# A fused vision-transformer layer: order and buffers of the joined norm and router stage, and the first two tiles of the first expert step split in it

## The edit

The affinities get two PSUM banks instead of one, so that their transpose into a bank waits for the selection two steps back instead of the last one. Centring gets three banks instead of two. TensorE makes the logits of step k ahead of turning back the inverse roots of step k+2. VectorE scales all four spans first, then finds the best scores of step k-1, then inverts the roots of step k+2, then picks, then stores the rows. ScalarE and GpSimd split the first two tiles of the expert stage near the end of the joined stage into buffers of their own, and the expert stage takes its first two tiles from there.

```diff
--- before.py
+++ after.py
@@ -862,6 +862,10 @@
         gu_lo = sb("gu_lo", [D, NE, 2 * D], F32R)
         down_hi = sb("down_hi", [D, NE, D], F32R)
         down_lo = sb("down_lo", [D, NE, D], F32R)
+
+        FIRST = 2
+        first_hi = sb("first_hi", [D, FIRST, XC], F32R)
+        first_lo = sb("first_lo", [D, FIRST, XC], F32R)
         raw = ExitStack()
         gu_raw = raw.enter_context(nc.sbuf_tensor("gu_raw", [D, NE, 2 * D], F32))
         down_raw = raw.enter_context(nc.sbuf_tensor("down_raw", [D, NE, D], F32))
@@ -885,6 +889,7 @@
             W = E + 8
             CHUNKS = [0, 4, 8, 12, NE]
             BY_POOL = (1, 3)
+            CEN2 = 3
             sq = sb4("sq2", [D, SPANS, XC])
             std = sb4("std", [128, XC])
             inv_std = sb4("inv_std2", [128, BLOCKS, SPANS])
@@ -905,10 +910,10 @@
             inv = sb4("inv", [128, 2, Q])
             gate = sb4("gate", [128, 2, Q, E])
             gate_t_sb = sb4("gate_t_sb", [128, 2, 2, 128])
-            cen_ps = ctx.enter_context(nc.psum_tensor("cen2_ps", [D, 2, 512], F32))
+            cen_ps = ctx.enter_context(nc.psum_tensor("cen2_ps", [D, CEN2, 512], F32))
             var_ps = ctx.enter_context(nc.psum_tensor("var2_ps", [128, 512], F32))
             logit_ps = ctx.enter_context(nc.psum_tensor("logit_ps", [128, 512], F32))
-            aff_ps = ctx.enter_context(nc.psum_tensor("aff_ps", [128, 512], F32))
+            aff_ps = ctx.enter_context(nc.psum_tensor("aff_ps", [128, 2, 512], F32))
             gate_ps = ctx.enter_context(nc.psum_tensor("gate_ps", [128, 512], F32))
 
 
@@ -945,6 +950,7 @@
             gate_out = [sem("gate_out0"), sem("gate_out1")]
             weights_high = sem("weights_high")
             flagged = sem("flagged")
+            first_high = sem("first_high")
             block = ctx.enter_context(nc.Block())
 
             def span(n):
@@ -954,8 +960,8 @@
 
                 return 0 <= i < STEPS
 
-            def aff_of():
-                return aff_ps[:, 0:XC].rearrange("p (b c e) -> p b c e", b=BLOCKS, c=SPANS)[:, :, :, 0:E]
+            def aff_of(i):
+                return aff_ps[:, i % 2, 0:XC].rearrange("p (b c e) -> p b c e", b=BLOCKS, c=SPANS)[:, :, :, 0:E]
 
             def by_block(t):
                 return t.rearrange("p (b c) e -> p b c e", c=SPANS)
@@ -964,8 +970,8 @@
             def _(pe):
                 def centring(i, c):
                     n = i * SPANS + c
-                    after(pe, copied, n - 1)
-                    pe.matmul(cen_ps[:, n % 2, 0:XC], centre[:, :].bitcast(F32), resid[:, span(n)],
+                    after(pe, copied, n - CEN2 + 1)
+                    pe.matmul(cen_ps[:, n % CEN2, 0:XC], centre[:, :].bitcast(F32), resid[:, span(n)],
                               start=True, stop=True).then_inc(centred, 1)
 
                 def variance(i):
@@ -1002,9 +1008,9 @@
 
                 def turn_affinities(i):
                     pe.wait_ge(aff_t_ready, i + 1)
-                    after(pe, picked_ready, i)
+                    after(pe, picked_ready, i - 1)
                     for b in range(BLOCKS):
-                        mm = pe.transpose(aff_ps[:, bass.ts(b, 128)], aff_t[:, i % 2, bass.ts(b, 128)], eye[:, :])
+                        mm = pe.transpose(aff_ps[:, i % 2, bass.ts(b, 128)], aff_t[:, i % 2, bass.ts(b, 128)], eye[:, :])
                     mm.then_inc(aff_ready, 1)
 
                 def count(i):
@@ -1036,10 +1042,11 @@
                         turn_roots(k + 2)
                     if has(k + 3):
                         centring(k + 3, 3)
+                    if has(k):
+                        logits(k)
                     if has(k + 2):
                         turn_back(k + 2)
                     if has(k):
-                        logits(k)
                         turn_affinities(k)
 
             @block.scalar
@@ -1049,8 +1056,8 @@
                     act.wait_ge(centred, n + 1)
                     if c not in BY_POOL:
                         after(act, var_ready, i)
-                        act.activation(sq[:, c, :], cen_ps[:, n % 2, 0:XC], ACT.Square)
-                    act.activation(xn[:, span(n)], cen_ps[:, n % 2, 0:XC], ACT.Copy).then_inc(copied, 1)
+                        act.activation(sq[:, c, :], cen_ps[:, n % CEN2, 0:XC], ACT.Square)
+                    act.activation(xn[:, span(n)], cen_ps[:, n % CEN2, 0:XC], ACT.Copy).then_inc(copied, 1)
 
                 def root(i):
                     act.wait_ge(var_ready, i + 1)
@@ -1091,6 +1098,9 @@
                         affinities(k)
                     if 0 <= k < len(CHUNKS) - 1:
                         high_weights(k)
+                    if k == len(CHUNKS) - 1:
+                        act.activation(first_hi[:, :, :], xn[:, 0:FIRST * XC].rearrange("d (s t) -> d s t", s=FIRST),
+                                       ACT.Copy).then_inc(first_high, 1)
 
             @block.gpsimd
             def _(pool):
@@ -1123,6 +1133,11 @@
                         square(k + 3, 3)
                     if 1 <= k < len(CHUNKS):
                         low_weights(CHUNKS[k - 1], CHUNKS[k])
+                    if k == len(CHUNKS):
+                        pool.wait_ge(first_high, 1)
+                        for t in range(FIRST):
+                            pool.tensor_tensor(first_lo[:, t, :], xn[:, t * XC:(t + 1) * XC],
+                                               first_hi[:, t, :].bitcast(F32), ALU.subtract)
 
             @block.vector
             def _(dve):
@@ -1145,7 +1160,7 @@
 
                 def best(i):
                     dve.wait_ge(aff_ready, i + 1)
-                    dve.tensor_tensor(by_block(score[:, i % 2, :, 0:E]), aff_of(),
+                    dve.tensor_tensor(by_block(score[:, i % 2, :, 0:E]), aff_of(i),
                                       eb_sb[:, :].unsqueeze(1).unsqueeze(1).broadcast_to([128, BLOCKS, SPANS, E]),
                                       ALU.add).then_inc(score_ready, 1)
                     dve.wait_ge(score_ready, i + 1)
@@ -1165,7 +1180,7 @@
                     dve.wait_ge(left_ready, i + 1)
                     after(dve, gate_ready, i - 1)
                     after(dve, gate_turned, i - 1)
-                    dve.scalar_tensor_tensor(by_block(picked[:, i % 2, :, :]), by_block(left[:, :, 0:E]), LOWEST, aff_of(),
+                    dve.scalar_tensor_tensor(by_block(picked[:, i % 2, :, :]), by_block(left[:, :, 0:E]), LOWEST, aff_of(i),
                                              ALU.is_le, ALU.mult).then_inc(picked_ready, 1)
                     dve.wait_ge(picked_ready, i + 1)
                     dve.tensor_reduce(total[:, :], picked[:, i % 2, :, :], AX.X, ALU.add).then_inc(total_ready, 1)
@@ -1181,18 +1196,16 @@
                 dve.wait_ge(score_clear, 1)
                 for k in range(-2, STEPS + 1):
                     if has(k):
-                        scale(k, 0)
-                        scale(k, 1)
+                        for c in range(SPANS):
+                            scale(k, c)
+                    if has(k - 1):
+                        best(k - 1)
                     if has(k + 2):
                         inverse(k + 2)
-                    if has(k):
-                        scale(k, 2)
-                        scale(k, 3)
+                    if has(k - 1):
+                        pick(k - 1)
                     if has(k + 2):
                         store_rows(k + 2)
-                    if has(k - 1):
-                        best(k - 1)
-                        pick(k - 1)
                 dve.wait_ge(gate_stored, STEPS)
                 counts = gate_ps[0:1, COUNT_AT:COUNT_AT + STEPS * E].rearrange("o (i e) -> o i e", e=E)
                 dve.scalar_tensor_tensor(bits[:, :, :], counts, 0.0,
@@ -1334,7 +1347,7 @@
 
                 def low_columns(i, s):
 
-                    pool.wait_ge(tile_high, i * XN + s + 1)
+                    pool.wait_ge(tile_high, i * XN + s + 1 - FIRST)
                     buf = bass.ds((i & 1) * XT + s * XC, XC)
                     pool.tensor_tensor(f_lo[:, buf], xn[:, bass.ds(i * XT + s * XC, XC)], f_hi[:, buf].bitcast(F32),
                                        ALU.subtract).then_inc(tile_split, 1)
@@ -1359,7 +1372,7 @@
 
                 pool.memset(start_note[:, 0:1], 0.0).then_inc(gates_free, 2)
                 pool.memset(start_note[:, 1:2], 0.0).then_inc(gates_in, 16)
-                for s in range(XN):
+                for s in range(FIRST, XN):
                     low_columns(0, s)
                 over_steps(pool, "pool", shared_unit, routed_unit, [(tiles, XN, XN)])
 
@@ -1371,9 +1384,11 @@
 
                     par = i & 1
                     if e == 0:
-                        pe.wait_ge(tile_split, i * XN + s + 1)
+                        after(pe, tile_split, i * XN + s + 1 - FIRST)
                     cols_ = bass.ds(par * XT + s * XC, XC)
                     hi, lo = f_hi[:, cols_], f_lo[:, cols_]
```

(7 more changed lines are left out.)

## The program it belongs to

```python
h = tokens(x)
h = h + attn(layernorm(h))
xf = layernorm(h)                                  # (9216, 128)
shared = (silu(xf @ sg.T) * (xf @ su.T)) @ sd.T
affinity = sigmoid(xf @ gate_w.T)                  # (9216, 16)
_, sel = top_k(affinity + expert_bias, 3)
sel_aff = take(affinity, sel)
gating = sel_aff / (sel_aff.sum(-1) + 1e-9)
routed = sum over the 3 of gating * (silu(xf @ eg.T) * (xf @ eu.T)) @ ed.T
out = h + shared + routed
```

## Baseline

| | |
|---|---|
| time, median of 3 runs | 1003.22 us (1003.14 to 1004.84) |
| the profiled execution: its time, its span | 1000.65 us, 997.7 us |
| granted TensorE clock over the span | 0.964 |
| busy: TensorE, VectorE, ScalarE, GpSimd | 91%, 67%, 65%, 64% |
| joined stage, first to last instruction | 515.1 to 601.9 us |
| expert stage, first instruction | 604.8 us |
| ScalarE's table load for Silu there | 605.67 us, lasting 1.28 us |

### Profiler output for the unedited kernel

How to read it: one execution, slowest core, us unless ns; L and a number is a source line. 1 busy time by engine, 2 the same in 40 slices (tenths; PEclk the granted TensorE clock), 3 DMA queues, 4 the chain that set the end, 5 groups by cost and what they waited for, 6 DMA issues and landing times. The chain is left out here.

```text
span 997.7 us, 24320 instructions
## 1 busy us (share of the span) xinstructions
PE 908.7 (91%) x6862; PEld 810.6 (81%) x6862; DVE 664.6 (67%) x2473; ACT 652.0 (65%) x2226; POOL 641.5 (64%) x654
## 2 busy tenths in 40 slices
PE   6999979999999999999967657898998999989987
PEld 5777759999999999999943226897997988989987
DVE  2565557777777777777723595677676776757766
ACT  1333359998999998999947514564665655656655
POOL 1454447888877888777821556576675785867656
PEclk9999989999999999999989767999999999999999
DMA  9767414433333433333232112233232323323322
GB/s 349 251 213 247 160 55 125 130 125 110 110 115 125 137 113 109 110 118 121 89 118 113 73 43 70 102 125 130 98 128 99 121 104 122 136 73 122 129 99 95
DMA packets 31545, 124.95 MB, mean 125 GB/s; under 512 B 3698, under 2 KB 15242, under 8 KB 27018
## 3 DMA queue, kind: packets, MB, share of 16 engines
q1 hardware_dynamic: 28568, 117.41, 34.2%
q10 hardware_dynamic: 2802, 5.52, 1.5%
HBM read 117.28 MB, written 5.64 MB: 123 GB/s over the span
## 5 line engine op out<-in xcount | busy, mean ns | idle before, releaser
L1344 POOL TENSOR_TENSOR hidden_lo<-hidden,hidden_hi 128x384 fp32r<-128x384 f32 x216 | 240.9, 1116 | 120.7 <-ACT hidden_hi L1455 119.1
L721 ACT ACTIVATE probs<-probs,neg_max 128x144 f32<-128x144 f32 x576 | 230.9, 405 | 2.4 <-DVE neg_max L813 2.3
L1513 DVE TENSOR_TENSOR silu<-silu,gates 128x384 f32<-128x384 f32 x192 | 126.1, 657 | 97.9 <-ACT silu L1441 48.7
L1441 ACT ACTIVATE silu<-g_ps 128x384 f32<-128x384 f32 x216 | 105.3, 488 | 85.4 <-PE g_ps L1383 83.6
L1455 ACT ACTIVATE hidden_hi<-hidden 128x384 fp32r<-128x384 f32 x216 | 113.2, 524 | 66.2 <-DVE hidden L1484 60.4
L627 PEld LDWEIGHTS attn_ps<-k_sb,y 128*128 128x128 f32 x1024 | 137.5, 192 | 7.2 <-issue 0.4
L627 PE MATMUL attn_ps<-k_sb,y 128*128 128x144 f32 x1024 | 143.0, 288 | 0.0
L563 POOL TENSOR_TENSOR probs<-probs,inv_sum 128x1152 f32<-128x1152 f32 x64 | 135.2, 2112 | 0.0
L813 DVE CUSTOM_DVE_ANT_0 probs<-attn_ps,bias 128x144 f32<-128x144 f32 x512 | 126.9, 299 | 11.7 <-PE attn_ps L627 10.9
L1484 DVE TENSOR_TENSOR hidden<-silu,u_ps 128x384 f32<-128x384 f32 x216 | 119.6, 554 | 19.2 <-POOL hidden_lo L1344 5.1
L721 ACT ACTIVATION_READ_ACCUMULATOR probs<-probs,neg_max 128x1 f32 x576 | 110.4, 192 | 0.0
(11 more groups left out here) (191 smaller groups left out, 2071.8 us busy)
## 6 DMA issues: line engine op xcount, KB each, us to landing
bias<-cb_dram SPq DMA_DIRECT2D x32, 1152.0 KB
gates<-gates_dram SPq DMA_DIRECT2D x48, 768.0 KB, 4.0
patches<-xp SPq DMA_DIRECT2D x32, 858.0 KB, 4.6
bias_rest<-cb_dram SPq DMA_DIRECT2D x64, 72.0 KB
inv_all<-rows_dram SPq DMA_DIRECT2D x6, 768.0 KB, 4.0
out<-resid ACTq DMA_DIRECT2D x6, 768.0 KB, 4.5
gu_raw<-egu_t SPq DMA_DIRECT2D x1, 2176.0 KB, 8.2
down_raw<-ed_t SPq DMA_DIRECT2D x1, 1088.0 KB, 10.4
```

The lines of the kernel that those rows point to most:

```text
L721: a = act.activation(probs[:, par, m, t, :], probs[:, par, m, t, :], ACT.Exp, bias=neg_max[:, par, m, t:t + 1], scale=-1.0, accum_out=row_ ...
L1344: pool.tensor_tensor(hidden_lo[:, s, :], hidden[:, s % 2, :], hidden_hi[:, s, :].bitcast(F32), ALU.subtract).then_inc(hidden_split, 1)
L1513: dve.tensor_tensor(silu[:, s % 2, :], silu[:, s % 2, :], gates[:, bass.ds(b + s * XC, XC)], ALU.mult).then_inc(gates_free if last else ga ...
```

## On the chip

New time over old: 0.990, so faster.

The changed kernel takes 994.26 us, the median of 4 runs (992.94 to 995.24), against 1004.03 us before (4 runs, 1003.14 to 1005.59). The ratio is 0.990 with a 95% interval of 0.9881 to 0.9919: faster by 9.8 us, where 10.4 us were forecast.

What follows compares the result with a forecast made beforehand. The prediction took a loop between TensorE and VectorE to bound the joined stage; 6.2 us from the bank and clock, 3.2 us from VectorE's order and 1 us from the early split made 10.4 us, or 992.8 us, between 988.8 and 996.5.

Steps and rivals of the forecast that it cites:

- The limit of the stage: Joined stage: TensorE's transpose of affinities waits for VectorE's pick, whose next picks wait for roots fed by TensorE's later work.
- The second affinity bank: Joined stage: takes the pick out of the loop, freeing about 2.6 us twice; 6.2 us with the returning 1 us.
- The order on VectorE: Last round with roots: scalings and best scores leave the path between inversion and pick, some 3.2 us.
- The clock: Four centring products ending the first wait took 2.73 us, before it 1.46; about 1 us should return with idle time gone.
- The early split of two tiles: Expert stage: first product can start some 1.5 us ahead, but the first Silu waits for its table; 1 us taken.
- The moved logits and the third centring bank: Joined stage: both claimed to be worth nothing here.
- The other side: Stored rows wait behind the pick, inverse roots late for scaling: 3.2 us over four rounds, 1005.6 us; slower 0.02.

## Review

### Why the prediction was right on the time and wrong on the cause

The prediction said 992.8 us, the kernel takes 994.26 us; it forecast a gain of 10.4 us and the medians show 9.8. That it came so near is in part luck, since it credited the wrong part of the change with most of the gain. The main cause of the gain is the new order of VectorE's work in a round. With that order alone, put into the kernel before, the time was 994.74 us and the ratio 0.9925 (0.9903 to 0.9947). With the old order put back into the changed kernel it was 1007.78 us, slower than before by 0.53%. So the order is the part without which nothing is gained.

**The limit of the stage: right, but one edge of it was taken for the whole.** The prediction saw a loop between TensorE and VectorE: the transpose of affinities waits for VectorE's pick, and the next pick waits for roots that TensorE's later work feeds. What closes this loop is more than that one wait. TensorE also counts the picked experts and turns their gates ahead of the next variance, and both need the same pick.

**The second affinity bank: wrong step.** It was to free 2.6 us twice, and 1 us of clock with it, 6.2 us. Two banks alone in the kernel before gave a ratio of 1.0003 (0.9975 to 1.0030), and the changed kernel with one bank, and all else of the change, still gave 0.9906 (0.9878 to 0.9935), beside 0.990 with two. Alone, the bank moves the wait by one instruction: the count of the pick then waited 2.20 us where the transpose had waited 3.56. In the changed kernel the bank has nothing to do, since the pick is over at 552.99 us and the sigmoid delivers only at 554.10. The step failed because the waits of 3.57 and 3.56 us were read as belonging to the bank, and it was not asked whether the pick would be earlier by the other half of the change.

**The order on VectorE: right in kind, credited too little.** The prediction gave it 3.2 us, once, in the last round that inverts roots: the scalings and the best scores that stood between the inversion and the pick. It left the 0.5 us of stored rows out, though the new order puts them behind the pick too. It acts in all three rounds that have both roots and a pick. From the start of the inversion to the start of the pick the profiles show 3.11 us before and 0.16 after, 3.11 and 0.16, and 3.91 and 0.15. That is 9.7 us taken from behind the roots and put into the wait for them. The two errors nearly cancelled: in two rounds the transpose then waited only 0.64 and 0.29 us, for the sigmoid, much as forecast, but it was the order that removed the wait for the pick.

**Where the 6.9 us of the profiled pair lie.** From the first centring to the variance of step 3 (counting from 0) the changed kernel is 2.9 us slower (28.6 against 25.7 us). From there to the variance of step 4 it gains 3.1 us (11.6 against 14.7). To the variance of step 5 it gains 1.0 us (11.8 against 12.8). From there to the end of step 2's pick it gains 4.3 us (6.3 against 10.6), and 1.3 us behind it.

The 2.9 us have three parts, which the other profiles tell apart. The third centring bank and the moved logits gain 0.8 us up to the variance of step 1: it begins 11.36 us into the stretch in the two profiles that have them and a granted clock of 1.00 there, and 12.14 us before. The granted clock was 0.87 in the changed kernel's own profile, and the variance began at 13.05 us; those 1.7 us are not the change's, as a second profile of the kernel before shows the like (0.88, 13.82 us). The last 2.0 us lie between the variances of steps 2 and 3, 10.1 us against 8.1. There GpSimd's square took 2.87 us instead of 0.83 beside four scalings, and the variance waited 1.22 us for it:

```profile
537.38 0.81 PE L983 MATMUL var_ps<-sq,mean_cols 128*32 128x384 f32 x2 [1.22 <-POOL sq L1111]
```

The three profiles that have the new order and three centring banks all show it. With the new order alone, and with the old order in the changed kernel, it was 8.1 us; the second profile of the kernel before shows 9.2 us. In that second profile the whole stretch was 96.1 us against 91.4 in the first. With a clock of 1.00 up to the variance of step 1 the changed kernel with one affinity bank took 83.0 us for the stretch, 8.5 us less than the first profile of before, nearer to the 9.8 us of the medians.

**The clock: right at the place that was named.** The prediction let 1 us return at the four centring products behind the first wait for the pick, and they went from 2.73 to 1.46 us. The granted clock is 0.79 of full speed from 515 to 605 us before and 0.82 from 515 to 600 us after.

**The early split of two tiles: right, a little less.** 1 us was forecast; TensorE's first expert product comes 0.68 us sooner after the stage's start (1.02 against 1.70 us), and the first Silu starts 0.71 us sooner (2.36 against 3.07 us after it). The forecast let the Silu wait for its table; the table was there at 602.43 us and the Silu still waited for its product until 602.67. This is read from the two profiles and was not tried alone.

**The moved logits and the third centring bank: not worth nothing.** The prediction put them at nothing. They gain 0.8 us at the start, and with the old order on VectorE the rest of the change made the kernel slower, 1007.78 against 1002.47 us. There the roots are turned back behind the logits, and the row store waited 1.35 and 1.95 us with best and pick behind it. The new order puts the pick ahead of that store, and in the changed kernel no store waits in those rounds. That the logits are what costs the time is read from these rows; neither of the two was tried alone, and in that profile the granted clock was also lower where the time was lost (0.60 against 0.86).

**The other side: did not come.** Inverse roots coming late for the scaling, by 3.2 us in each of four rounds, were to give 1005.6 us. Only three rounds have both a pick and a store, and no scaling of the changed kernel waits for the roots in its profile.

**Not foreseen.** Beside four scalings back to back GpSimd can be held up: apart from the square above, its gating product took 2.56 us instead of 0.69 in three rounds, and one turn of the gates ahead of a variance waited 1.43 us. When the best scores were put ahead of the scalings the product took 0.51 us and that wait was gone, but the time stayed (995.03 us). The scalings then took 3.23 us for four instead of 1.94 and stood behind the best scores, and a later group of logits waited 1.85 us for them.

### What to carry to other kernels

Where two engines feed each other in rounds, write down what stands between the input that an engine waits for and the result that the other one needs, and move all that is ready earlier into the wait; here this was worth 0.75% by itself, of the 1.0% of the whole change. A wait that names one consumer isn't yet a reason for a second buffer: look whether the next instructions of the waiting engine need the same result, and whether another part of the change makes it come sooner. Price the parts of a change together, since one of them may be harmless only beside another. And compare medians: a single pair of profiles put this gain at 6.9 us, where the medians put it at 9.8.

### What the runs showed of the hardware

VectorE's products of two SBUF tiles and GpSimd's can hold each other up. GpSimd's timeline of the changed kernel while the pipeline fills, and VectorE's beside it:

```profile
532.13 0.83 POOL L1111 TENSOR_TENSOR sq<-xn 128x384 f32<-128x384 f32 x1 [3.23 <-ACT xn L1060]
534.37 2.87 POOL L1111 TENSOR_TENSOR sq<-xn 128x384 f32<-128x384 f32 x1 [1.42 <-ACT xn L1060]
```

```profile
534.61 1.94 DVE L1158 TENSOR_TENSOR xn<-xn,inv_all 128x384 f32<-128x384 f32 x4
```

The same square took 0.83 us alone and 2.87 us when it met four scalings, and it ended 0.7 us after the last of them. The gating product 128x192 took 2.56 us in the same way and ended 0.4 us after the scalings. The two are recorded as starting 0.24 and 0.25 us ahead of them. The recorded start doesn't tell which engine is held. With the new order alone in the kernel before, the same square, again recorded 0.24 us ahead of four scalings, took 0.83 us and the scalings 2.41 us. In two profiles of the unchanged kernel before, a square 0.23 or 0.24 us ahead of two scalings took 0.82 us in the one (the scalings 1.47) and 1.93 us in the other (the scalings 1.00). Where GpSimd was in a run of weight splits, VectorE's four scalings took 3.23 us instead of 1.94 and GpSimd's split 1.04 instead of 0.73.

The Trainium skill, page "SBUF — State Buffer", section "SBUF: two separate sides", calls the ports that VectorE and GpSimd share an exclusive lock, held for a whole instruction, that also a VectorE instruction with two SBUF inputs takes. By that rule, the traces agree in that one of the two is held while the other runs at its usual pace, 2.87 us beside 1.94 or 0.83 us beside 2.41; but GpSimd, once held, was held through four instructions of VectorE in a row and not through one.

The same program's joined stretch was 91.4 us in one execution and 96.1 us in another. The four centring products that follow the first turned-back roots took 1.46 us in the one and 2.57 us in the other, with a granted clock over the stretch's first 12.1 and 13.8 us of 1.00 and 0.88, and over all executions of the kernel before the time ran from 996.64 us, at a mean granted clock of 0.974, to 1008.70 us, at 0.963.
